# Slot attention with the query and key weights multiplied once: keys from the product, no projection of the slots in the iterations

**Profile.** One profiled execution on the slowest core, in us unless ns is written; L12 is line 12 of the kernel. 1 busy time (PEld: TensorE's weight loads), 2 busy tenths in 40 slices (PEclk: granted clock), 3 DMA queues, 4 the chain that ended last, 5 costly groups with the idle time before them and its releaser, 6 DMA issues.

```text
span 3093.2 us, 41105 instructions
## 1 busy us (share of the span) xinstructions
PE 2194.1 (71%) x13697; PEld 1380.8 (45%) x13719; DVE 1782.0 (58%) x4656; ACT 1294.1 (42%) x2533; POOL 1079.6 (35%) x1152
## 2 busy tenths in 40 slices
PE   3368988888843885788888886666677776415994
PEld 2246644544432654444444443444434443313662
DVE  4873377777631444454646456787787787331434
ACT  2255544444432332556565654222344444312441
POOL 8842222322256664010000001222233322575563
PEclk9689999999956998899999998777899998557997
DMA  6229300000001112000000006990000001112335
GB/s 186 94 70 189 48 15 10 10 18 10 1 29 41 38 41 91 16 1 14 1 14 1 1 1 99 204 147 1 14 8 15 8 15 39 45 52 60 83 81 190
DMA packets 213972, 154.50 MB, mean 50 GB/s; under 512 B 31523, under 2 KB 189928, under 8 KB 213763
## 3 DMA queue, kind: packets, MB, share of 16 engines
q1 hardware_dynamic: 181696, 103.71, 16.7%
q0 software_dynamic: 15456, 35.36, 3.4%
q10 hardware_dynamic: 16614, 12.80, 1.4%
HBM read 66.14 MB, written 86.45 MB: 49 GB/s over the span
## 4 chain that ended last, share of the span: by engine, by line
PE 40%; DVE 22%; POOL 11%; ACT 9%; issue 6%; DMA 4%; SPq 1%; POOLq 0%; ACTq 0%; DVEq 0%
PE ps L2241 4%; POOL disp L2197 4%; DVE arena L1094 4%; DVE arena L1087 3%; ACT arena L357 3%; PE ps L1511 3%; PE ps L1512 3%; DVE arena L954 3%; POOL arena L1071 2%; PE ps L1980 2%; PE ps L2261 2%; PE ps L804 2%; PE ps L1489 2%; PE ps L797 2%; PE ps L1500 2%
## 5 line engine op out<-in xcount | busy, mean ns | idle before, releaser
L357 ACT ACTIVATE arena<-x_res,shift,rs 128x128 f32<-128x128 f32 x512 | 201.6, 483 | 189.7 <-DVE shift L350 140.2
L339 POOL TENSOR_SCALAR rs<-mv 128x8 f32<-128x8 f32 x32 | 7.8, 245 | 608.5 <-DVE mv L307 608.3
L1094 DVE TENSOR_REDUCE arena<-arena 128x8 f32<-128x512 f32 x256 | 162.8, 677 | 93.4 <-ACT arena L1046 73.6
L1071 POOL TENSOR_TENSOR arena<-arena 128x512 f32<-128x512 f32 x64 | 90.8, 1419 | 329.9 <-DVE arena L1097 329.9
L370 PE MATMUL ps<-cst,arena 128*128 128x128 f32 x448 | 83.0, 343 | 146.6 <-ACT arena L357 111.6
L2050 POOL TENSOR_TENSOR arena<-arena 128x256 f32<-128x256 f32 x128 | 82.2, 662 | 255.5 <-DVE arena L1097 255.5
L2204 POOL DMA_INDIRECT ydst<-arena x136 | 132.1, 972 | 108.8 <-DVE arena L2423 86.5
L961 PE MATMUL ps<-arena 128*32 128x64 f32 x4096 | 110.8, 235 | 74.2 <-POOL arena L2050 70.0
L2197 POOL DMA_INDIRECT disp<-arena x128 | 125.2, 978 | 76.1 <-issue 38.7
L980 PE MATMUL ps<-arena 128*128 128x512 f32 x256 | 143.9, 645 | 11.0 <-DVE arena L1087 11.0
L2432 DVE TENSOR_TENSOR arena<-ps,arena 128x512 f32<-128x512 f32 x68 | 47.0, 692 | 180.2 <-ACT arena L2318 180.2
(11 more groups left out here) (358 smaller groups left out, 6128.3 us busy)
## 6 DMA issues: line engine op xcount, KB each, us to landing
disp<-blank SPq DMA_DIRECT2D x6, 8450.0 KB, 90.3
arena<-disp SPq DMA_DIRECT2D x204, 65.0 KB, 1.9
arena<-ctxT SPq DMA_DIRECT2D x48, 256.0 KB
arena<-ydst SPq DMA_DIRECT2D x32, 256.0 KB, 5.2
arena<-in_upw POOLq DMA_DIRECT2D x9, 512.0 KB, 4.0
arena<-in_dnw POOLq DMA_DIRECT2D x9, 512.0 KB, 4.7
x_res<-in_x SPq DMA_DIRECT2D x16, 256.0 KB, 8.1
arena<-in_ctx SPq DMA_DIRECT2D x16, 256.0 KB, 5.6
```

Of the source, the lines that this page charges most:

```text
L357: last = act.activation((into or tile_of)(fl, u, t), fl.xs(i, u)[:, t * 128:(t + 1) * 128], ACT.Identity, bias=shift[:, u, t:t + 1], scale ...
L1071: eng.tensor_tensor(p3, p3, reciprocals(u, b).unsqueeze(2).to_broadcast([128, HP, S]), ALU.mult)\
L1094: dve.tensor_reduce(sums(u, b), prob[u][buf].rearrange("p (h k) -> p h k", h=HP), AX, ALU.add).then_inc(bs["sum"], 1)
```

**Starting point.**

| what | value |
|---|---|
| median of three runs | 3085.09 us |
| the profiled execution, its own time | 3095.04 us |
| its span | 3093.2 us |
| PE, PEld, DVE, ACT, POOL busy, share of the span | 71%, 45%, 58%, 42%, 35% |
| L1484 PE MATMUL, 96 records | 592 ns each as median, first at 1265.8 us, last at 1847.3 us |
| 1458 to 1507 us: PE, PEld, DVE, ACT busy | 42.11, 21.20, 29.91, 26.28 us of 49.00 |
| granted TensorE clock, 1458 to 1507 us | 0.93 |
| table load of ScalarE, L1563, in two iterations that follow each other | begins at 1472.36 and at 1520.12 us |

**Computes.**

```python
Pn = rmsnorm(P, input_norm_w)              # P is the context
k_proj = Pn @ Wk.T
v_proj = Pn @ Wv.T
for _ in range(3):
    sn = rmsnorm(slots, slot_norm_w)       # slots * rsqrt(mean(slots * slots) + eps) * w
    q_proj = sn @ Wq.T
    scores = jnp.einsum('bkd,bmd->bkm', q_proj, k_proj) * SCALE
    attn = jax.nn.softmax(scores, axis=-2)
    attn = attn / (jnp.sum(attn, axis=-1, keepdims=True) + EPS)
    updates = jnp.einsum('bkm,bmd->bkd', attn, v_proj)
    slots = gru_cell(updates, slots, gru_wih, gru_whh, gru_bih, gru_bhh)
...
x = x + jnp.tanh(g_xattn[2]) * _L2_xattn_ref(_layernorm(x, axis=-1), ctx_1024, ...)
```

**Modification.** At the head of stage 2 the two scaled weights are transposed on TensorE, copied to SBUF, and multiplied there; the product takes the place of the key weights. In stage 5 the matmul on the slots goes, and VectorE multiplies the slots themselves, from SBUF, with the root. The waits for `q` go, and with them the one for `kT` on TensorE.

```diff
+        turned2 = g1[3][:, 0, 0:256]
         def l0f_prep_pe(pe):
             ...
             pe.matmul(rows(P[0][2][:], 4), ones, rowc[:, 0:4, :], start=True, stop=True)
+            for k in (0, 1):
+                last = pe.transpose(P[0][3][:, 256 + 128 * k:384 + 128 * k], w2[:, k, :], eye)
+            last.then_inc(W["turned"], 1)
             pe.wait_ge(W["column"], 2)
             pe.matmul(rows(P[0][3][:, 0:256], 2), ones, rowc[:, 4:6, :], start=True, stop=True).then_inc(W["turned"], 1)
+            pe.wait_ge(W["column"], 3)
+            pe.matmul(P[1][0][:, 128:256], turned2[:, 128:256], turned2[:, 0:128], start=True, stop=True).then_inc(W["turned"], 1)
         def l0f_prep_dve(dve):
             ...
-            dve.wait_ge(W["turned"], 3)
+            dve.wait_ge(W["turned"], 4)
+            dve.tensor_copy(turned2, P[0][3][:, 256:512]).then_inc(W["column"], 1)
             dve.tensor_copy(rowc[:, 0:4, :], rows(P[0][2][:], 4))
-            dve.tensor_copy(rowc[:, 4:6, :], rows(P[0][3][:, 0:256], 2)).then_inc(W["folded"], 1)
+            dve.tensor_copy(rowc[:, 4:6, :], rows(P[0][3][:, 0:256], 2))
+            dve.wait_ge(W["turned"], 5)
+            dve.tensor_copy(w2[:, 1, :], P[1][0][:, 128:256]).then_inc(W["folded"], 1)
         def l2x_pe(pe):
             ...
                     for pair in PAIRS:
-                        for u in pair:
-
-                            if it == 0:
-                                pe.wait_ge(s4["kT"], V4(i, u))
-                                pe.wait_ge(ln["xn"], N4(s4, i, u))
-                            else:
-                                pe.wait_ge(b4["new"], n[u] - 4)
-                            pe.matmul(PB[u][:], w2[:, 0, :], slots[u], start=True, stop=True).then_inc(b4["q"], 1)
                         for u in pair:
                             pe.wait_ge(b4["sq"], n[u])
         def l2x_dve(dve):
             ...
                         dve.wait_ge(b4["rs"], n[u])
-                        dve.wait_ge(b4["q"], n[u])
-                        dve.tensor_tensor(q2[u], PB[u][:], xn4[u], ALU.mult).then_inc(b4["qs"], 1)
+                        dve.tensor_tensor(q2[u], slots[u], xn4[u], ALU.mult).then_inc(b4["qs"], 1)
```

More of the change, by code:

```diff
@@ L2102, in build @@
                           ("x_kept", "r"), ("lg", "rg"), ("xn_tok", "z"), ("chosen", "keep"), ("ranked", "t2"), ("xTs", "n"),
[1 row of a table removed]
[1 row of a table added]
                           ("xn_kept", "at"), ("sg", "hn"), ("sum", "xh"), ("gate", "state")):
             retired(name, b4[old], 4 * ITERS * STEPS4)
+        retired("hT", b4["q"], 0)
         for k in range(AHEAD):
```

**After the run.** Run time stayed within half a per cent, up by 0.4%.

The changed kernel takes 3098.78 us (median of six runs, 3096.86 to 3102.87) beside 3086.26 us of the kernel before (six runs, 3084.32 to 3091.53): a ratio of 1.004 with a 95% interval from 1.0027 to 1.0053. It is slower by 0.4%, a small change but clear of the noise.

The account below looks back on a forecast made before the run. It took TensorE mostly not to end the waits in stage 5; ScalarE's squares did in the second and third iterations. Sum: 3085 + 12 + 1 - 1.6, about 3096 us; 8 chances in 10 for 3080 to 3109 us.

Parts of the forecast that it names:

- Neither projection shortens the second and third iterations: Stage 5, eight iterations: both pairs' sums start on ScalarE's square, so removing the projections ahead of them wins 0 us.
- 0.4 us won in each first iteration: First iterations: the 1.72 us projection is on the chain, but ScalarE's last eviction limits the win; 1.6 us over four steps.
- After the 2.18 us gap the clock had fallen: First pair, second and third iterations: four passes took 3.26 us after the idle time, 1.73 us undisturbed.
- The second pair's sum falls to the lower level: A 2.3 us gap opens ahead; the sum takes 3.3 for 1.98 us, 1.3 us in most iterations, 12 us.
- The preparation costs 1 us: Ahead of stage 2: two transposes, a copy, a matmul, a copy and two hand-overs add an estimated 1 us.
- the clock holds: Other side: clock survives the new gap or recovers as early; first iterations return 1.72 us each in four steps; 3079 us.

**Why the prediction was right, and where it was mis-sized.**

The main cause of the slowdown: the projections that the change removed had filled TensorE's idle time, and without them the granted clock was at its lower level, 0.50 of full speed, more often when TensorE's work was what everything waited for: over all or part of the second sum in six of the twelve iterations, where it had been 1.00 over all twelve second sums before. Over the stage that was changed, the granted clock was 0.92 before and 0.89 after. With the 48 removed matmuls put back into the changed kernel and their results thrown away, all else left as changed, that clock was 0.92 again and the kernel took 3089.36 us beside 3088.84 us before (ratio 0.9999, 0.999 to 1.0009), where the change alone had a ratio of 1.004 (1.0027 to 1.0053). Predicted were 3096 us; measured were 3098.78 us.

In each of the twelve iterations of stage 5 (four steps of three) TensorE sums the squares of the slots for a first and then for a second pair of chunks; the removed projections stood just ahead of these two sums. Scores and softmax follow, and then a burst of matmuls, the denominators and updates, up to the first matmul of the gated cell.

- **"Neither projection shortens the second and third iterations": right.** The first pair's sum still starts on ScalarE's square, after 3.89 us of idle time for 2.18 before, and the second pair's after 2.33 us. Where the clock was as before, such an iteration was as long as before to 0.01 us.
- **"0.4 us won in each first iteration": about so at the first sum, but not at the end.** In the third step the first sum started 0.35 us earlier after the table load (13.95 for 14.30 us) and the second sum 0.24 us (18.27 for 18.51 us), and in the others it was the same to 0.01 us. The burst took it back in two of the four steps: it was 9.1 and 9.2 us long in the first iterations of the first and the fourth step, for 8.6 and 8.7 us before, and so these two were 0.30 and 0.26 us longer, while that of the third step was 0.14 us shorter. The prediction had no term for a slower burst.
- **"After the 2.18 us gap the clock had fallen": read too early.** Before the change, in all eight second and third iterations, the granted clock was 1.00 over the idle time of 2.17 us and over the first 0.5 us of the first sum; within the next 0.3 us it fell, and from 0.8 to 3.2 us into the sum it was 0.50. It then came back ahead of the second sum, which had 1.00. That the first sum ran mostly at the lower level stands; that the gap ended at it does not.
- **"The second pair's sum falls to the lower level": right, and it is the step that carries the result; its size was wrong in both factors.** The prediction put it at 1.3 us in each of nine or so of twelve iterations, 12 us. The profile has a slow second sum in six of the twelve, with 0.10 to 3.54 us each, 1.8 us on average and 10.9 us together. In four of the six the clock did not fall anew in the gap that opened, it failed to come back there: it had fallen in or ahead of the first sum and stood at 0.50 over the whole gap. The six are dearer than foreseen because the low clock is not confined to the second sum: in the costliest iteration the sum took 1.80 us more, the first pair's sum and what leads to the second 0.49 us more, and the burst behind the softmax 1.23 us more, 3.52 in all. Two errors, too many iterations and too little for each, nearly cancelled, which was luck: stage 5 grew by 11.3 us, where 12 - 1.6 = 10.4 us were forecast.
- **"The preparation costs 1 us": small as said.** From the first of VectorE's copies there to the first transpose of stage 2 it is 247.48 - 243.39 = 4.09 us after the change for 247.51 - 243.95 = 3.56 us before, 0.5 us more.
- **The way to the other side, "the clock holds", did not come about**, but it was near in part of the stage: in six iterations the second sum ran at a granted clock of 1.00 all the same (1.98 us). With the matmul put back for the second pair alone, all twelve did, and the kernel took 3087.95 us (ratio 0.9996, 0.9986 to 1.0005). With it put back for the first pair alone 3093.88 us (1.0016, 1.0003 to 1.0029).

Before the change a fall of the clock came in every iteration: the first denominator of the burst took 2.07 or 2.08 us in all twelve, for 0.86 us at 1.00. TensorE waited for ScalarE ahead of the first sum in the second and third iterations (2.17 us before the change, 3.89 us after) and for VectorE ahead of the burst (3.6 us in both kernels). And after the idle times of 2.2 us before the change the first sum started with the clock at 1.00, which fell to 0.50 while it ran, so that eight of eight first sums of second and third iterations took 3.2 to 3.3 us for 1.98.

What stays open is why a given iteration came out slow or fast at equal gaps. The runs show that it changes from iteration to iteration; they do not show what sets it.

**What to carry to other kernels.**

In this kernel, where TensorE idles in every iteration, work off the critical path was not free to remove: without 48 projections it took 0.4% longer (ratio 1.004). Before taking a matmul out of a kernel whose profile shows such idle time, look at the granted clock of the next stretch that everything waits for, and at the idle time that opens ahead of it. Where the clock falls in one stretch, look also where it comes back: here the removed matmuls stood between the fall and the next sum, and the clock went from 0.50 to 1.00 while the second of them ran (1477.39 to 1479.93 us, before the change). A faster clock in the sums only moved the slow stretch here, to the next gap and the burst (9.6 us for 8.6 us), so count a win over the whole iteration: with unread matmuls that fill the gaps ahead of both sums the kernel took 3089.21 us (beside 3088.84 us before the change), with the softmax gap filled as well 3064.83 us (beside 3087.27 us, 0.85% less). Of the kernels with unread matmuls only the one that filled all three gaps of the iteration was faster than the kernel before; the softmax gap filled alone was not tried.

**What the runs showed of the hardware that I had not expected.**

After the same idle time the clock was not always the same: with 3.9 us of idle time ahead of it the first pair's sum took from 1.98 us (at 1689.19 us) to 3.78 us (at 1361.09 us) in the changed kernel. Here is the iteration with the first of these two (L1490 is the sum of squares, `[3.92 <-ACT arena L1571]` the idle time ahead of it in us and the instruction that ended it, ScalarE's square):

```profile
1689.19 1.98 PE L1490 MATMUL ps<-arena,cst 128*128 128x512 f32 x4 [3.92 <-ACT arena L1571]
1693.50 3.22 PE L1490 MATMUL ps<-arena,cst 128*128 128x512 f32 x4 [2.33 <-ACT arena L1571]
```

Here the first sum ran at a granted clock of 1.00 after the longer gap. The second, after the shorter, began at 1.00 (over its first 0.5 us) and the clock fell to 0.50 as it ran (0.60 as a mean). So the clock fell while TensorE was at work and the idle time lay behind it, as in eight of eight first sums before the change, after 2.2 us of idle time. And once it had fallen, whether it came back in a gap differed: in the gap of 2.33 us ahead of the second sum the granted clock was 0.50 at 1364.87 us and 0.86 as a mean at 1481.85 us. Both are from one run, the profiled one of the changed kernel; whether the same iterations come out slow in another run is not shown by its one profile.
